# First query block of the attention scores in plain float32 instead of three split matmuls

## The diff under test

The scores of the first query block are one plain float32 matmul of q and k that are not split; ScalarE copies the first 128 positions of each batch of q and k into buffers of their own, `q_first` and `k_first`. Of q the split copy now holds the second 128 positions of each batch only; k is still split in full, since the second query block needs all keys. The low part waits for both copies.

```diff
--- before.py
+++ after.py
@@ -101,7 +101,9 @@
     WqkvT = wide.split("WqkvT", [P, HC, (NH + 2 * NKV) * D])
     WprojT = wide.split("WprojT", [P, NH, HID])
     kT = wide.split("kT", [P, NKV, TP])
-    qT = wide.split("qT", [P, QPG, TP])
+    qT = wide.split("qT", [P, QPG, 2, P])
+    q_first = wide.tile("q_first", [P, QPG, 2, P])
+    k_first = wide.tile("k_first", [P, NKV, 2, P])
     xn = cm.wk[:].rearrange("p (t k) -> p t k", t=TT)
     xnT = high_end.split("xnT", [P, HC, TP])
     stage = cm.Room(cm, "a", high_end.at, cm.END).tile("stage", [P, 6, 1024])
@@ -214,10 +216,23 @@
         if what == "v":
             return v[:, name[2], :], NKV * D
         if what == "q":
-            return qT[:, name[3], :], TP
+            return qT[:, name[3], :, :], TP
         if what == "o":
             return oT[:, :, name[2], :], QPG * P
         return pT[:, :, name[1] % QPG, :], CW
+
+    def by_block(name):
+
+        return bank[banks.bank(name)][:].rearrange("p (b h k) -> p b h k", b=2, h=2)
+
+    def first_block(name):
+
+        return k_first[:, name[2], :, :] if name[0] == "k" else q_first[:, name[3], :, :]
+
+    def halves(n, name):
+
+        seen = banks.uses[n][:banks.count(name)]
+        return sum({"s": 0, "q": 2, "k": 2}.get(other[0], 1) for other in seen)
 
     x_v = cm.x.rearrange("b (t p) k -> p (b t) k", p=P)
 
@@ -275,10 +290,14 @@
             n = banks.bank(name)
             dst, width = dst_of(name)
             src = bank[n][:, 0:width]
-            if len(dst.hi.shape) == 3:
+            if name[0] == "q":
+                src = by_block(name)[:, :, 1, :]
+            elif len(dst.hi.shape) == 3:
                 src = src.rearrange("p (a b) -> p a b", a=dst.hi.shape[1])
             act.wait_ge(full[n], banks.count(name))
             act.activation(dst.hi, src, ACT.Copy).then_inc(half[n], 1)
+            if name[0] in ("q", "k"):
+                act.activation(first_block(name), by_block(name)[:, :, 0, :], ACT.Copy).then_inc(half[n], 1)
 
         def split_hi(n):
             act.wait_ge(w_loaded[n], 16)
@@ -323,14 +342,12 @@
             n = banks.bank(name)
             dst, width = dst_of(name)
             src = bank[n][:, 0:width]
-            if len(dst.lo.shape) == 3:
+            if name[0] == "q":
+                src = by_block(name)[:, :, 1, :]
+            elif len(dst.lo.shape) == 3:
                 src = src.rearrange("p (a b) -> p a b", a=dst.lo.shape[1])
-            dve.wait_ge(half[n], banks.count(name) - quiet(n, name))
+            dve.wait_ge(half[n], halves(n, name))
             dve.tensor_tensor(dst.lo, src, dst.hi.bitcast(F32), ALU.subtract).then_inc(free[n], 1)
-
-        def quiet(n, name):
-
-            return sum(other[0] == "s" for other in banks.uses[n][:banks.count(name)])
 
         splits = iter(range(len(PIECES)))
 
@@ -460,9 +477,9 @@
                 copied(("q", p, g, i))
                 if i == 0:
                     copied(("k", p, g))
-            mm3(pe, bank[n][:, 0:P], qT[:, i, b * S:b * S + P], kT[:, g, b * S:b * S + P], True, True)
-            mm3(pe, bank[n][:, P:CW], qT[:, i, b * S + P:b * S + S], kT[:, g, b * S:b * S + S],
-                True, True).then_inc(full[n], 1)
+            pe.matmul(bank[n][:, 0:P], q_first[:, i, b, :], k_first[:, g, b, :], start=True, stop=True,
+                      skip_group_check=True)
+            mm3(pe, bank[n][:, P:CW], qT[:, i, b, :], kT[:, g, b * S:b * S + S], True, True).then_inc(full[n], 1)
 
         def transposes(u):
             pe.wait_ge(prob_ready, 2 * (u + 1))
```

## What the kernel has to compute

```python
NH, NKV, D = (16, 4, 128)
qkv = jnp.einsum('bsh,ph->bsp', x, weight_qkv).reshape(b, s, NKV, GROUP)
q = qkv[..., :QPG * D].reshape(b, s, NKV, QPG, D)
k = qkv[..., QPG * D:(QPG + 1) * D]
v = qkv[..., (QPG + 1) * D:]
scores = jnp.einsum('bsgqd,btgd->bgqst', q, k) * scale
scores = jnp.where(causal, scores, jnp.finfo(scores.dtype).min)
attn = jax.nn.softmax(scores, axis=-1)
out = jnp.einsum('bgqst,btgd->bsgqd', attn, v)
return jnp.einsum('bse,he->bsh', out.reshape(b, s, NH * D), weight_proj)
```

## The kernel as it stood

| | |
|---|---|
| time, median of 3 runs | 941.53 us (941.32 to 941.83) |
| span of the profiled execution (its own time isn't recorded) | 942.9 us |
| TensorE busy, matmuls | 857.6 us (91%), 5165 instructions |
| TensorE busy, weight loads | 738.0 us (78%) |
| VectorE busy | 547.9 us (58%) |
| ScalarE busy | 444.5 us (47%) |
| GpSimd busy | 270.5 us (29%) |
| TensorE's share of the chain that ended last | 75% |
| granted TensorE clock, mean | 0.971 |

### One profiled run, no edit

The page is one execution under the profiler, slowest core; times in us unless marked ns, Lnnn a source line. Parts: engine busy times, 40 slices in busy tenths (PEclk is TensorE's granted clock), DMA queues, the critical chain, the costliest instruction groups (busy, mean ns, idle before and its releaser), DMA issues.

```text
span 942.9 us, 15579 instructions
## 1 busy us (share of the span) xinstructions
PE 857.6 (91%) x5165; PEld 738.0 (78%) x5166; DVE 547.9 (58%) x1579; ACT 444.5 (47%) x1130; POOL 270.5 (29%) x397
## 2 busy tenths in 40 slices
PE   5899999999999999998888989989753999999995
PEld 4788889988899889997765868868652787888884
DVE  5677656665666656564666776858756622222221
ACT  3766665665656665665442443343433522222221
POOL 1233222323233223223011120513561323232322
PEclk9999999999999999999999999999976999999998
DMA  8000998000000000002063454437993233333332
GB/s 310 3 2 20 300 298 218 1 1 1 2 1 1 23 2 1 1 22 69 24 121 58 90 111 90 107 65 183 250 356 114 40 48 49 50 50 50 51 50 29
DMA packets 62913, 76.89 MB, mean 82 GB/s; under 512 B 3328, under 2 KB 54656, under 8 KB 62720
## 3 DMA queue, kind: packets, MB, share of 16 engines
q1 hardware_dynamic: 55104, 64.61, 26.8%
q0 software_dynamic: 7744, 11.44, 7.0%
HBM read 30.65 MB, written 28.61 MB: 63 GB/s over the span
## 4 chain that ended last, share of the span: by engine, by line
PE 75%; DVE 7%; DMA 7%; ACT 3%; issue 3%; SPq 2%; POOL 1%; another core or an unknown queue 0%; POOLq 0%; DVEq 0%; ACTq 0%
PE bank_y L1746 7%; PE bank_s L40 5%; PE bank_s L42 5%; PE bank_s L41 5%; PE bank_o L40 4%; PE bank_t L471 4%; PE bank_o L42 4%; PE bank_o L41 4%; PE bank_y L40 4%; PE bank_q L40 4%; PE bank_y L42 4%; PE bank_y L41 4%; PE bank_q L41 4%; PE bank_q L42 4%; DMA b_VW_lo<-b_VWs_lo 3%
## 5 line engine op out<-in xcount | busy, mean ns | idle before, releaser
L267 POOL TENSOR_TENSOR a_prob<-a_prob,a_rinv 128x128 f32<-128x128 f32 (+1 forms) x256 | 124.2, 506 | 310.2 <-DVE a_rinv L358 308.0
L329 DVE TENSOR_TENSOR a_pT_lo<-bank_t,a_pT_hi 128x384 fp32r<-128x384 f32 x128 | 70.5, 551 | 103.1 <-ACT a_pT_hi L281 103.1
L281 ACT ACTIVATE a_pT_hi<-bank_t 128x384 fp32r<-128x384 f32 x128 | 62.8, 491 | 120.1 <-PE bank_t L471 120.1
L292 ACT ACTIVATE a_prob<-a_masked,a_negmax 128x128 f32<-128x128 f32 (+1 forms) x256 | 113.9, 454 | 0.0
L1105 POOL DMA_INDIRECT out_dram<-b_y,b_rows x39 | 62.8, 1611 | 160.1 <-DVE b_y L1522 157.1
L1515 DVE TENSOR_TENSOR b_xT_lo<-bank_o,b_xT_hi 128x256 fp32r<-128x256 f32 x39 | 16.6, 425 | 119.4 <-ACT b_xT_hi L1224 119.4
L391 DVE CUSTOM_DVE_ANT_0 a_masked<-bank_s,a_causal 128x128 f32<-128x128 f32 (+1 forms) x256 | 80.2, 350 | 9.2 <-PE bank_s L42 9.2
L40 PE MATMUL bank_s<-a_kT_hi,a_qT_hi 128*128 128x128 f32 (+1 forms) x256 | 80.8, 315 | 0.0
L1746 PE MATMUL bank_y<-b_We,b_interT 128*128 x312 | 75.4, 384 | 2.0 <-issue 1.2
L40 PE MATMUL bank_y<-a_WprojT_hi,a_oT_hi 128*128 128x256 f32 x256 | 72.7, 284 | 0.5 <-DVE a_oT_lo L329 0.5
L42 PE MATMUL bank_y<-a_WprojT_hi,a_oT_lo 128*128 128x256 f32 x256 | 72.2, 282 | 0.0
(11 more groups left out here) (335 smaller groups left out, 2408.2 us busy)
## 6 DMA issues: line engine op xcount, KB each, us to landing
slots<-a_nobody SPq DMA_DIRECT2D x1, 16641.0 KB, 67.3
b_VW_hi<-b_VWs_hi SPq DMA_DIRECT2D x16, 512.0 KB, 6.2
b_VW_lo<-b_VWs_lo SPq DMA_DIRECT2D x16, 512.0 KB, 9.9
b_W<-in_L_ffn_w_kernel_dram SPq DMA_DIRECT2D x16, 512.0 KB, 6.2
b_rows<-slots SPq DMA_DIRECT2D x39, 129.0 KB
b_We<-in_L_ffn_wo_kernel_dram SPq DMA_DIRECT2D x8, 512.0 KB
a_stage<-n_L_attn_weight_qkv_dram SPq DMA_DIRECT2D x5, 512.0 KB, 8.6
x_WqT<-in_L_xattn_Wq_dram SPq DMA_DIRECT2D x1, 2048.0 KB, 8.4
```

The source lines that it names most:

```text
L267: pool.tensor_tensor(prob[:, u % 3, a:b], prob[:, u % 3, a:b], rinv[:, u % 4, i:i + 1].to_broadcast([P, b - a]), ALU.mult)\
L281: act.activation(dst.hi, src, ACT.Copy).then_inc(half[n], 1)
L292: act.activation(prob[:, u % 3, a:b], masked[:, u % 2, a:b], ACT.Exp, scale=-1.0, bias=negmax[:, u % 4, i:i + 1], accum_out=rowsum[:, u % ...
L329: dve.tensor_tensor(dst.lo, src, dst.hi.bitcast(F32), ALU.subtract).then_inc(free[n], 1)
```

## Forecast, written ahead of the run

TensorE was taken to bound the self-attention stage: 0.22 us spared in each of 128 units gives 28 us, less 1 to 2 us for waits, with ScalarE's added copies keeping up. Predicted 915 us, range 909 to 922.

## Timing with the edit

Run time went down by 1.0%.

| | before | after |
|---|---|---|
| time, median of 4 runs | 941.68 us (941.32 to 941.95) | 930.61 us (930.33 to 932.16) |
| ratio | | 0.9896, 95% interval 0.987 to 0.9921 |
| span of the profiled execution | 942.9 us | 929.0 us |
| start of the last unit's first exponential | 442.83 us | 433.18 us |

A forecast was written before the change was run, and what follows sets the result against it.

The forecast's parts named there:

- 28 us spared by TensorE: First query block's scores in self-attention: 0.53 us becomes 0.31 us, sparing 0.22 us in each of 128 units, 28 us.
- TensorE bounds the stage: Self-attention, 200 to 280 us: TensorE busy 79.86 of 80 us, so time spared there should come off the end.
- A plain float32 128x128 matmul costs 0.111 us: First query block's new scores matmul: priced at 0.111 us, from 0.89 / 8 us.
- The first split matmul behind a float32 one holds TensorE for 0.20 us: Wide block's first scores matmul, now behind a float32 one: 0.20 us, making the new stretch 0.31 us.
- the 0.53 us of before: Old scores stretch, from the first block's first split matmul to the wide block's second matmul: 0.53 us.
- ScalarE keeps up with the added copies: Split q and added k copies in attention: 18 us more ScalarE work over some 400 us, about 60% busy.
- 1 to 2 us given back to waits, in short steps without a projection: Attention steps of 2.9 instead of 3.1 us: some may wait for ScalarE's or VectorE's copies, costing 1 to 2 us.
- The other side: Two copies in a row delay exponentials and transposed-probability copies; TensorE waits 0.25 us every unit: 943 us; slower, chance 0.03.

## Afterwards

### Why the prediction was wrong

The forecast was 915 us, made of 28 us spared by TensorE less 1 to 2 us for waits. It had the direction and the engine right, and the main size wrong. A step is here the time from the last matmul of one unit's scores to that of the next; every fourth step also has the matmuls of the probabilities and the values, and is called held, the other three kinds free.

**TensorE bounds the stage: right, in three steps of four.** The free steps fell by 0.116, 0.111 and 0.106 us each, and TensorE is busy 80.00 of 80 us between 200 and 280 us after the change, at a granted clock of 1.00. The held steps gained nothing, though the busy time doesn't show them as waiting.

**A plain float32 128x128 matmul costs 0.111 us: wrong, and the main cause.** It costs 0.22 us, so that the change spares TensorE 0.11 us a unit and not 0.22; over 128 units that is 14 us of the missing 15.6. The price was read from a row of eight instructions that took 0.89 us. They are eight records but four matmuls: the program fills that bank with four (`for j in range(4)`), and each float32 matmul is two passes with a weight load each. The profile of before already told it in another row, of the experts' output: 39 tiles with 4 float32 matmuls each stand there as x312 records, not x156 (then the busy time and the mean of one in ns, and the idle time before them):

```profile
L1746 PE MATMUL bank_y<-b_We,b_interT 128*128 x312 | 75.4, 384 | 2.0 <-issue 1.2
```

With operands typed fp32r in place of float32, so that one record is left for each matmul, the kernel took 921.07 us, 9.5 us less than the changed kernel; the free steps became up to 0.116 us shorter, which is a second pass. The Trainium skill, page "FP8 and Floating Point Precision", section "TensorE Precision Notes", counts "4 passes" for true float32. The traces here show two records, each with 0.112 us for 128 columns and 0.218 us for 256: at 2.4 GHz that is 2 cycles a column in each record, 4 in all. If a pass is one cycle a column, the sum agrees with the page, though the count in the profile is two.

**The first split matmul behind a float32 one holds TensorE for 0.20 us: right as a number, and no cost.** It is 250.98 - 250.78 = 0.20 us after the change. But such a record starts only 0.03 us behind the one before, 0.08 us early, and the 0.53 us of before began with such a record too, so that both sides of the difference were 0.08 us too long and the error fell out.

**ScalarE keeps up with the added copies: right, and they were over-priced.** The forecast gave them 18 us. A copy of 256 columns takes 380 or 392 ns, as forecast (389), but the added one starts 0.117 us before the end of the copy ahead of it (median of 64), and ScalarE's busy time rose by 8.0 us only (444.5 to 452.5). With only the copies doubled on the kernel before it took 940.61 us against 941.13, and with TensorE's part of the change alone and no added copy 930.32 us against 930.61.

**1 to 2 us given back to waits, in short steps without a projection: too small, and in the wrong place.** The steps that gained nothing are the held ones, 32 of the 128: 4.165 us before and 4.171 after. In them TensorE goes from the transposes to the values by the scores and a part of the projection alone, and meanwhile ScalarE copies the transposed probabilities (0.49 us), then VectorE makes their low part (0.56 us). That chain set the start of the values in the kernel before already: in 29 of 32 places the weight load of the first matmul of the values starts 0.052 to 0.054 us behind the end of VectorE's copy, before the change and after it alike. So the 0.11 us that TensorE is spared in such a step went into a longer wait, 32 x 0.11 = 3.5 us in all. With the transposes moved to the middle of the fill before these steps the wait is gone. In the changed kernel the held steps then took 4.046 us and the kernel 928.58 us; the same move on the kernel before brought the held steps from 4.165 to 4.134 us, and the time shows nothing of it (942.0 against 941.71 us). For each step that the move reached this is a wait of 0.146 us after the change and of 0.036 before it. Most of these waits stand in no list: for the stretch from 60 to 420 us the view of the waits of TensorE's matmuls in the changed kernel has only

```profile
PE bank_t L488 <- POOL a_prob L282: 0.5, 1, 0.5
PE bank_o L40 <- DVE a_pT_lo L350: 0.2, 1, 0.2
```

since the wait of some 0.1 us hides under the modelled end of the matmul before, which still counts as busy. (The same view of the weight loads has 1.7 us in 5 times for this copy, and has them also with the transposes moved, so they aren't the waits in question.) The Trainium skill, page "Perfetto Trace Analysis", section "Tensor Engine Instruction (MATMUL, LD_WEIGHTS)", says that a matmul's end in the profile is estimated and not observed; the trace agrees: in the changed kernel the last matmul before the values is recorded up to 252.09 us (251.81 + 0.28), behind the start at 251.97 us of one that had waited.

**The other side:** the forecast held against itself a wait of 0.25 us in every unit and 943 us. By its own numbers that is 0.25 x 128 = 32 us, and so some 945 us. It didn't come: the free steps gained the 0.11 us that TensorE was spared.

**The sum, mended:** 0.111 us x 96 steps = 10.7 us, and 9.65 us is what the attention stage became shorter by (442.83 to 433.18 us at the last unit's first exponential). The steps at its two ends gained less than the average. The time fell by 11.1 us. The 1.4 us more lie within what the stages behind scatter by: the median time less that start in the stage was between 497.3 and 500.7 us over the eleven kernels, and the kernel before alone ran between 936.36 and 946.66 us in the 48 runs beside the experiments. The granted clock goes with it: those two runs have a mean of 0.978 and 0.969. In the eleven traces it is 1.00 up to that exponential, and behind it TensorE has a granted clock of 0.50 (the level of 1.2 GHz) for 47.7 to 62.4 us, 56.7 in the kernel before and 52.4 in the changed one. Whether the change gives a fraction of a microsecond behind the stage stays open.

### What to carry to other kernels

Before a price is taken from a grouped row, divide the records by the number of instructions that the program issues: a plain float32 matmul stands in the profile as two, so a time per record is half its price. Plain float32 against three split matmuls is a matter of columns: 0.22 against 0.34 us at 128, 0.44 against 0.36 at 256. And when work is taken off an engine that is busy all the time, compare the chain across the other engines with what TensorE does meanwhile, step kind by step kind, by the start of the weight load and not of the matmul; where such a chain already sets the pace, by as little as 0.03 us, a step of that kind gains nothing, and the lists of waits hardly show it. What helps then is to start the chain earlier: that was worth 0.03 us a step before the change and 0.14 after it.

### What the runs showed of the hardware that wasn't expected

- A split fp32r matmul of 128 columns takes 0.11 us, hardly less than one of 256 with 0.12 us, in one trace at the same clock. The weight loads start just as far apart (253.14, 253.25 and 253.36 us in the kernel before), and both have a weight tile of 128 columns. The Trainium skill, page "TensorE: Matmul & The Clock Gate", section "LDWEIGHTS (loading the stationary operand)", gives the load of P columns P/1.2 ns, for 128 an estimated 107 ns, which agrees with the spacing, though a load is recorded as 0.19 us long; no run here changed the weights' size to test it.
- Switching between float32 and fp32r is all but free. The first fp32r matmul behind a float32 pass is recorded 0.03 us behind it, and the next one 0.20 us later, 0.23 in sum, which is what the two take where nothing is switched (0.11 + 0.12). With one more such switch in a step, by transposes put in the middle of an fp32r fill, the step took 3.02 us in place of 3.01. Only the record moves.
- A wait of TensorE of some 0.1 us stands in no list of waits, as told above, and one of 0.03 us doesn't even show in the matmul's start. It was found by the distance from the end of the copy to the start of the weight load: 0.052 to 0.054 us where TensorE waited (29 of 32 places before and after the change), 0.6 us where the transposes were made earlier (0.595, median, in the changed kernel). The first matmul itself is recorded 0.123 us behind the copy before the change and 0.055 after, though both waited.
